# Reordering the first stage of a recurrent layer with routed experts over four engines

### What is the reference?

```python
xn = layernorm(x)
# recurrent branch
u = einsum('btd,edh->ebth', xn, W_in) + b_in            # in_r, in_i, o
nu, theta, gamma = exp(params_log); lam = exp(-nu + 1j*theta)
h = scan(h = lam*h + gamma*(in_r + 1j*in_i)) over t
out = h.real @ W_mid[0] + b_mid[0] - (h.imag @ W_mid[1] + b_mid[1]) + o
y = gelu(out @ w1 + w1_b) @ w2 + w2_b + out
s = layernorm(y)*ln_g + ln_b
# expert branch
e = argmax(xn @ Wg + bg)
f = gelu(xn @ W1[e]) @ W2[e]                            # tanh form of gelu
out = x + s * silu(f)
```

### What does the change do?

Only the order of work and its placement on the engines change; what is computed stays. More rows of blocks 0, 1, 4 and 5 are normalised on ScalarE and GpSimd and none of blocks 0 to 6 on VectorE; over all blocks ScalarE goes from 18 rows to 21, VectorE from 7 to 1, GpSimd from 7 to 10. On GpSimd the constants `place_id` and `fold` are made later, `normalise` of all blocks comes ahead of `gw` and the tables, and `bm` comes ahead of the tables. On ScalarE the square-root table load is called out after block 0. On VectorE the angles come ahead of the second block's statistics, the gate weights' low part `wg_l` after `diag`, and `m_l` ahead of the slots. On TensorE fillers come at the very start, and the wait for `wg_l` moves from ahead of the fillers to ahead of the logits.

```diff
-    ACT_ROWS = (2, 4, 4, 3, 1, 0, 3, 1)
-    DVE_ROWS = (2, 0, 0, 0, 2, 2, 0, 1)
-    POOL_ROWS = (0, 0, 0, 1, 1, 2, 1, 2)
+    ACT_ROWS = (4, 4, 3, 3, 2, 2, 2, 1)
+    DVE_ROWS = (0, 0, 0, 0, 0, 0, 0, 1)
+    POOL_ROWS = (0, 0, 1, 1, 2, 2, 2, 2)
...
-    WARM_FIRST = 16
+    WARM_FIRST = 22
...
# GpSimd
-            G.iota(place_id[:], pattern=[[1, CH], [CH, P]], base=LAST * CH * P, channel_multiplier=0,
-                   allow_small_or_imprecise_dtypes=True)
...
-            link(G.memset(fold[:], 0.0))
-            for a in range(2):
-                ins = G.affine_select(out=fold[:], ...
...
             G.tensor_scalar(glam[:, :, :], pw[:, :, 1, :], pexp[:, 2:3], None, ALU.mult).then_inc(lam_ready, 1)
+            normalise(2)
             normalise(3)
+            link(G.memset(fold[:], 0.0))
+            for a in range(2):
+                ins = G.affine_select(out=fold[:], ...
...
+            for bb in range(4, NB):
+                normalise(bb)
 
             pool.wait_ge(wmid_in, 16)
             G.tensor_scalar(gw[:, 0, :], wm[:, 0, :], pexp[:, 2:3], None, ALU.mult)
...
-            for bb in range(4, NB):
-                normalise(bb)
             pool.wait_ge(gw_ready, 1)
+            link(G.tensor_tensor(bm[:], bmid_c[:, 0:1], bmid_c[:, 1:2], ALU.subtract))
+            G.tensor_tensor(bm[:], bm[:], bin_c[:, 2:3], ALU.add).then_inc(table_bm, 1)
             mark(G.tensor_tensor(vbias[:, 0:2], lamt[:, 0, :, 0], lamt[:, 0, :, 1], ALU.add))
...
             inverse_std(0)
             inverse_std(1)
+            G.iota(place_id[:], ...).then_inc(places_ready, 1)
# ScalarE
             normalise(0)
+            load_table(ACT.Sqrt)
+            deviation(1)
             normalise(1)
-            deviation(1)
             upper_x(0)
             normalise(2)
             deviation(2)
+            normalise(3)
             upper_x(1)
-            normalise(3)
+            S.copy(v_h[:, 0, :, :], wi[:, 0:2, :])
             normalise(4)
-            S.copy(v_h[:, 0, :, :], wi[:, 0:2, :])
+            upper_x(2)
+            normalise(5)
+            deviation(3)
+            upper_x(3)
             act.wait_ge(vT_done, 1)
             S.copy(v_h[:, 1:3, :, :], ps_vT[0][:, :])
             S.copy(v_h[:, 3, :, :], ps_vT[1][:, 0:2 * D]).then_inc(vH_ready, 1)
-            upper_x(2)
-            deviation(3)
-            upper_x(3)
+            normalise(6)
+            normalise(7)
             upper_x(4)
-            normalise(6)
             upper_x(5)
-            normalise(7)
             upper_x(6)
-            upper_x(7)
-
             act.wait_ge(lam_ready, 1)
             act.wait_ge(wmid_in, 16)
...
             carry_parts(1)
             carry_parts(2)
+            upper_x(7)
             carry_parts(3)
+            carry_parts(4)
             act.wait_ge(lgT_done, 1)
             S.copy(lgT[:, :, :], ps_lg[:, :].rearrange("p (j q) -> p j q", j=CH)).then_inc(lgT_ready, 1)
-            carry_parts(4)
# VectorE
             stats(0)
-            stats(1)
 
             dve.wait_ge(exp_ready, 1)
...
             V.tensor_scalar(ang[:, 4:5], ang[:, 3:4], -1.0, TWO_PI / 4, ALU.mult, ALU.add).then_inc(ang_ready, 1)
+            stats(1)
             stats(2)
-            normalise(0)
             stats(3)
-            dve.wait_ge(wgH_ready, 1)
-            lower(wg_l, wg[:].unsqueeze(1).broadcast_to([P, NB, E]), wg_h).then_inc(wgL_ready, 1)
             stats(4)
+            inverse_std(1)
             stats(5)
-            inverse_std(1)
             dve.wait_ge(lam_ready, 1)
...
+            dve.wait_ge(wgH_ready, 1)
+            lower(wg_l, wg[:].unsqueeze(1).broadcast_to([P, NB, E]), wg_h).then_inc(wgL_ready, 1)
             stats(6)
+            inverse_std(2)
             stats(7)
-            inverse_std(2)
             lower_x(0)
-            normalise(4)
             lower_x(1)
-            normalise(5)
...
             carry_weights(3)
+            carry_weights(4)
...
-            carry_weights(4)
+            dve.wait_ge(mH_ready, 1)
+            lower(m_l[:, :, :], ps_m[:, :], m_h[:, :, :])
+            dve.wait_ge(table_bm, 1)
+            V.tensor_tensor_scan(obias[:], ...).then_inc(mL_ready, 1)
 
             dve.wait_ge(count_done, 1)
...
             rotate(0)
-            dve.wait_ge(mH_ready, 1)
-            lower(m_l[:, :, :], ps_m[:, :], m_h[:, :, :])
-            V.tensor_tensor_scan(obias[:], ...).then_inc(mL_ready, 1)
# TensorE
             pe.wait_ge(const_ready, 1)
+            busy(WARM, ps_rt)
             pe.wait_ge(win_in, 16 * 2)
...
-            pe.wait_ge(wgL_ready, 1)
...
             busy(WARM_FIRST, ps_rt)
             transposes(0)
-            busy(WARM_FIRST, ps_rt)
+            busy(WARM, ps_rt)
             transposes(1)
             busy(WARM, ps_rt)
             pe.wait_ge(diag_ready, 1)
             pe.wait_ge(wT_ready, 1)
             v_products(1)
             transposes(2)
+            transposes(3)
             v_products(2)
             v_products(3).then_inc(vT_done, 1)
-            transposes(3)
+            pe.wait_ge(wgL_ready, 1)
             logits(0)
             logits(1)
+            logits(2)
             transposes(4)
-            logits(2)
+            logits(3)
             transposes(5)
-            logits(3)
             transposes(6)
             pe.wait_ge(vL_ready, 1)
             early_sums(0, 0)
+            logits(4)
             transposes(7)
-            logits(4)
             early_sums(0, 1)
...
             logits_by_token()
-            early_sums(0, 3)
 
             pe.wait_ge(gw_ready, 1)
...
+            early_sums(0, 3)
             early_sums(1, 0)
             pe.wait_ge(onehot_ready, 1)
```

More of the change, by code:

```diff
@@ L254, in lru_moe @@
         fold_ready = sem("fold_ready")
+        places_ready = sem("places_ready")
+        table_bm = sem("table_bm")
         lgT_done = sem("lgT_done")
@@ L580, in _ @@
             G.tensor_scalar(glam[:, :, :], pw[:, :, 1, :], pexp[:, 2:3], None, ALU.mult).then_inc(lam_ready, 1)
+            normalise(2)
             normalise(3)
+            link(G.memset(fold[:], 0.0))
+            for a in range(2):
+                ins = G.affine_select(out=fold[:], in_=fold[:], compare_op=ALU.not_equal, fill=1.0,
+                                      base=-2 * E * (NB - 1) - a * E, pattern=[[2 * E, NB], [-1, E]], channel_multiplier=1)
+                if a == 0:
+                    link(ins)
+                else:
+                    ins.then_inc(fold_ready, 1)
+            for bb in range(4, NB):
+                normalise(bb)
             pool.wait_ge(wmid_in, 16)
@@ L605, in _ @@
             pool.wait_ge(decay_ready, 1)
-            mark(G.memset(bk(decay)[:, :, 0:1], 0.0))
-            link(G.tensor_tensor(bm[:], bmid_c[:, 0:1], bmid_c[:, 1:2], ALU.subtract))
-            G.tensor_tensor(bm[:], bm[:], bin_c[:, 2:3], ALU.add).then_inc(table_ready, 1)
+            G.memset(bk(decay)[:, :, 0:1], 0.0).then_inc(table_ready, 1)
             pool.wait_ge(filled, 16 * (RING + 1))
@@ L628, in _ @@
             inverse_std(1)
+            G.iota(place_id[:], pattern=[[1, CH], [CH, P]], base=LAST * CH * P, channel_multiplier=0,
+                   allow_small_or_imprecise_dtypes=True).then_inc(places_ready, 1)
             pool.wait_ge(gate_zero, 16)
@@ L681, in upper_x, with load_table, carry_parts @@
                        ps_x[bb % XB][:, :].rearrange("p (j c) -> p j c", j=CH)).then_inc(xH_ready, 1)
+            def load_table(func):
+                S.activation(unread[:], eps_c[:], func)
+            def carry_parts(l):
+                S.mul(wtmp[:, 0, l - 1, :], wm[:, 1, :], glam[:, 2, l:l + 1])
+                S.mul(wtmp[:, 1, l - 1, :], wm[:, 1, :], glam[:, 1, l:l + 1]).then_inc(wtmp_ready, 1)
             act.wait_ge(eps_ready, 1)
             normalise(0)
+            load_table(ACT.Sqrt)
+            deviation(1)
             normalise(1)
-            deviation(1)
             upper_x(0)
@@ L696, in _ @@
             S.copy(v_h[:, 3, :, :], ps_vT[1][:, 0:2 * D]).then_inc(vH_ready, 1)
-            upper_x(2)
-            deviation(3)
-            upper_x(3)
+            normalise(6)
+            normalise(7)
             upper_x(4)
-            normalise(6)
             upper_x(5)
-            normalise(7)
             upper_x(6)
-            upper_x(7)
             act.wait_ge(lam_ready, 1)
             act.wait_ge(wmid_in, 16)
-            def carry_parts(l):
-                S.mul(wtmp[:, 0, l - 1, :], wm[:, 1, :], glam[:, 2, l:l + 1])
-                S.mul(wtmp[:, 1, l - 1, :], wm[:, 1, :], glam[:, 1, l:l + 1]).then_inc(wtmp_ready, 1)
             carry_parts(1)
             carry_parts(2)
+            upper_x(7)
             carry_parts(3)
+            carry_parts(4)
             act.wait_ge(lgT_done, 1)
             S.copy(lgT[:, :, :], ps_lg[:, :].rearrange("p (j q) -> p j q", j=CH)).then_inc(lgT_ready, 1)
-            carry_parts(4)
```

(21 more changed lines are left out.)

### What did one profiled run look like?

How to read it: one execution, slowest core, us unless ns; L and a number is a source line. 1 busy time by engine, 2 the same in 40 slices (tenths; PEclk the granted TensorE clock), 3 DMA queues, 4 the chain that set the end, 5 groups by cost and what they waited for, 6 DMA issues and landing times.

```text
span 172.2 us, 3949 instructions
## 1 busy us (share of the span) xinstructions
PE 156.8 (91%) x1065; PEld 133.2 (77%) x1065; DVE 117.2 (68%) x406; ACT 89.2 (52%) x194; POOL 101.8 (59%) x174
## 2 busy tenths in 40 slices
PE   0159998999999999999999999999999999899991
PEld 0059877897884356766469999999999999899990
DVE  3999695789999999656576335263656655567744
ACT  3678687310003654264765566676766666574410
POOL 8888678606777777777801778754454455444200
PEclk9999999999999999999999999999999999999999
DMA  5999995000111111114366778788878898974073
GB/s 169 330 309 244 184 312 249 0 0 31 35 63 47 47 47 65 47 63 134 131 169 152 217 222 251 219 235 247 275 221 270 239 281 259 293 219 148 11 241 122
DMA packets 26822, 29.26 MB, mean 170 GB/s; under 512 B 3364, under 2 KB 18597, under 8 KB 26673
## 3 DMA queue, kind: packets, MB, share of 16 engines
q1 hardware_dynamic: 24224, 24.42, 50.5%
q0 software_dynamic: 2144, 4.26, 7.1%
q10 hardware_dynamic: 432, 0.33, 0.6%
HBM read 19.75 MB, written 9.45 MB: 170 GB/s over the span
## 4 chain that ended last, share of the span: by engine, by line
PE 79%; DVE 8%; DMA 5%; ACT 3%; issue 2%; SPq 0%; POOLq 0%; DVEq 0%
PE bank L1396 19%; PE bank L1409 18%; PE bank L1166 6%; PE bank L1168 6%; PE bank L1167 6%; PE bank L1327 4%; PE bank L1318 3%; PE bank L1304 3%; PE bank L1196 3%; DMA xn<-gate_rows 2%; PE bank L1385 2%; PE bank L1207 2%; PE bank L1337 2%; DVE st L836 2%; DMA x_sb<-x_dram 2%
## 5 line engine op out<-in xcount | busy, mean ns | idle before, releaser
L632 POOL DMA_INDIRECT gate_rows<-rot,token x35 | 34.6, 990 | 35.4 <-DVE rot L1099 31.9
L1396 PE MATMUL bank<-xsT,up_t 128*128 128x128 f32 x312 | 41.6, 277 | 0.9 <-DVE token L1087 0.4
L616 POOL DMA_INDIRECT sorted_rows<-xn,slot x32 | 32.6, 1018 | 15.8 <-issue 9.5
L1409 PE MATMUL bank<-down_w,hT 128*128 x312 | 41.2, 275 | 0.0
L1396 PEld LDWEIGHTS bank<-xsT,up_t 128*128 128x128 f32 x312 | 37.9, 192 | 2.0 <-DVE token L1087 1.6
L1409 PEld LDWEIGHTS bank<-down_w,hT 128*128 128x128 f32 x312 | 38.0, 192 | 0.0
L1099 DVE SCALAR_TENSOR_TENSOR rot<-th,bank 128x128 f32<-128x128 f32 x39 | 11.2, 287 | 33.8 <-ACT th L803 33.8
L800 ACT ACTIVATE hT<-bank 128x512 f32<-128x512 f32 x39 | 23.3, 597 | 17.2 <-PE bank L1396 17.2
L739 ACT ACTIVATE blk<-bank,obias 128x512 f32<-128x512 f32 x8 | 5.5, 686 | 24.3 <-PE bank L1304 20.4
L803 ACT ACTIVATE th<-bank 128x128 f32<-128x128 f32 x39 | 10.8, 277 | 14.0 <-PE bank L1409 12.8
L792 ACT ACTIVATE s_sb<-s_sb,fnmr,frstd 128x128 f32<-128x128 f32 x32 | 15.5, 483 | 0.0
(11 more groups left out here) (231 smaller groups left out, 316.1 us busy)
## 6 DMA issues: line engine op xcount, KB each, us to landing
up_t<-w_dram SPq DMA_DIRECT2D x39, 256.0 KB
xs_in<-sorted_rows SPq DMA_DIRECT2D x39, 66.0 KB
sorted_rows<-fill SPq DMA_DIRECT2D x4, 594.0 KB, 10.5
x_sb<-x_dram SPq DMA_DIRECT2D x8, 256.0 KB, 4.3
down_w<-w_dram SPq DMA_DIRECT2D x1, 2048.0 KB, 13.0
xn<-gate_rows SPq DMA_DIRECT2D x8, 256.0 KB, 4.8
out_dram<-x_sb SPq DMA_DIRECT2D x7, 256.0 KB, 3.8
gate_rows<-rot,token POOLq DMA_INDIRECT x35, 4.0
```

The lines of the kernel that those rows point to most:

```text
L616: G.indirect_dma_start(out=xs_dram, out_offset=bass.IndirectOffsetOnAxis(ap=slot[:, n:n + 1], axis=0), in_=xn[:, n, :], in_offset=None).th ...
L632: G.indirect_dma_start(out=gate_dram, out_offset=bass.IndirectOffsetOnAxis(ap=token[:, t:t + 1], axis=0), in_=gate[:, t % GRING, :], in_of ...
L1396: last = mm(ps_up[t % 2][:, c * P:(c + 1) * P], up_t[:, t % URING, c * P:(c + 1) * P], xsT[:, t % 2, :], start=True, stop=True)
L1409: last = mm(dst, hT[:, t % RING, c * P:(c + 1) * P], down_w[:, bass.ds(e + c * D, D)], start=(c == 0), stop=(c == HC - 1))
```

### How fast was the old version?

| what | us |
|---|---|
| median of 3 runs | 173.78 |
| lowest, highest | 173.12, 174.05 |
| the profiled execution's own time | 173.9 |
| its span in the profile | 172.2 |
| TensorE matmul busy | 156.8 (91%) |
| VectorE busy | 117.2 (68%) |
| GpSimd busy | 101.8 (59%) |
| ScalarE busy | 89.2 (52%) |

### What was predicted before the run?

The low part of block 7, the logits' last input, was taken to bound the first 39 us. Its 1.2 us gain, about 1.1 us at the slots, should reach the end: 172.6 us, range 171.5 to 173.9.

### What happened to the run time?

The kernel now needs 1.0% less time.

| | kernel before | changed kernel |
|---|---|---|
| median of 20 runs, us | 173.61 | 171.70 |
| ratio after to before, 95% interval | | 0.9896 [0.9869, 0.9924] |
| profiled execution: own time, us | 173.9 | 170.85 |
| its span, us | 172.2 | 169.1 |
| its mean granted TensorE clock | 1.0 | 0.986 |

The ratio is worth 1.8 us (0.0104 x 173.61). The two profiled executions differ by 3.1 us; single runs of one kernel spread over more than 2 us, and these two lie on opposite sides of their medians, so the ratio is the size to explain. Each ratio leaves out the runs that took over 1.5% longer than the fastest of their kernel, so it need not be the quotient of two medians. The kernel ended faster by over 0.5%, inside the forecast range.

A forecast was written before the change was run, and what follows sets the result against it.

The forecast's parts named there:

- ScalarE's last high part ends 0.5 to 1 us sooner: ScalarE's last copy, ending at 26.06 us: 3.7 us of waits nearly filled, against 1.3 of added rows and 1.2 of scalings.
- the first wait: ScalarE's 1.0 us idle for GpSimd's factors; claimed that the square-root table load falls into it.
- The low part of block 7 gains 1.0 to 1.6 us: Logits' last input, ending at 27.89 us: follows the last copy directly, first carry step's weights being made before; 1.2 us taken.
- Logits, slots and scatter follow rigidly: After the low part: logits, one-hot and counts follow; slots, ready at 38.73 us, and row scatter come about 1.1 us earlier.
- TensorE's transposes come some 2 us sooner and help: TensorE's early transposes: some 2 us sooner, helping fill ScalarE's waits ahead of its last copy.
- The way to the other side: GpSimd normalises ten rows, not seven: blocks 6 and 7 2 us later, end up to 0.9 later, 174.7 us; slower: 0.08.

### Why the time fell by 1.8 us, and the step that was mis-sized

The forecast was 172.6 us in 171.5 to 173.9, a gain of 1.2 us; measured were 171.7 us and a gain of 1.8 (ratio 0.9896, 0.9869 to 0.9924). The direction and the path were right, one term was too small, one was left out, and one reason was wrong.

The main cause: the logits are ready 2.0 us sooner (their products by token start at 27.43 in place of 29.45 us), because ScalarE and VectorE wait less ahead of the last blocks' high and low parts, and the slots, the scatter and the dense work of TensorE follow them. Another 0.3 us comes from M's low part, so that the first expert products start 2.3 us sooner. With ScalarE's two copies of the weight products alone put back ahead of the copy of block 2, ScalarE waited 2.21 us, the logits by token started at 29.25 us, and the kernel took 173.8 us (ratio 1.0026): the whole gain was gone. With ScalarE's scalings alone put back behind the last high part, VectorE waited 1.36 us ahead of the low part, the logits by token started at 28.86 us and the kernel took 172.1 us (ratio 0.9956, against 0.9896). For the copies the time shows that their new place is needed. For the scalings the trace shows it, while the intervals of the two ratios still overlap. The two losses, 1.8 and 1.4 us of the front, come to more than the 2.0 us that were won, and are not to be added.

Point by point:

- **ScalarE's last high part ends 0.5 to 1 us sooner.** Right: 0.91 us, with 21 rows in place of 18, since its idle waits fell from 1.0 + 1.2 + 1.5 us to 0.2 + 0.4. The reason given for the first wait, that the square-root table load falls into it, was wrong. That wait was for GpSimd's factors for block 1, whose four rows are ScalarE's in both kernels. In the changed kernel the factors were ready at 9.30 us, and the two added rows of block 0 kept ScalarE busy to 9.65; the table load came behind them.
- **The low part of block 7 gains 1.0 to 1.6 us, taken as 1.2.** This is the term that was mis-sized: it gained 2.02 us. The forecast saw that the low part would follow the high part directly, but left most of that out of the sum. Before the change it ended 1.83 us after the high part, because VectorE's list held the first carry step's weights ahead of it (0.62 us idle for ScalarE's scalings, 0.53 of work); after it, 0.72. The sum is 0.91 + 1.11 = 2.02. The forecast's own numbers, 0.5 to 1 us and a delay of 1.8 us that falls to one operation of 0.7, add up to 1.6 to 2.1.
- **Logits, slots and scatter follow rigidly.** Nearly: the slots came 2.04 us sooner, the first sorted load 2.8 and the first expert products 2.3. M's low part ran at 31.52 us, inside VectorE's wait for the counts, as forecast. What it saves TensorE was not in the sum: before, TensorE's first load of weights for M's products stood idle 0.39 us for the output bias behind M's low part, and from the logits to the first product with the carry it took 22.14 us, and after the change 21.87. With M's low part alone put back behind the slots it was 22.11; one run of that kernel took 172.78 us, too few for a time.
- **TensorE's transposes come some 2 us sooner and help.** They came 2.4 us sooner for block 0 and 1.7 for block 1, and in the kernel's time it was worth nothing that could be measured: with the wait for the gate weights back ahead of the fillers, TensorE's fillers started 4 us later and the kernel took 171.5 us (ratio 0.9907). In the traces it varies. The logits by token came at 27.39 us with that late start, and at 27.43 in the changed kernel, where the granted clock fell. In the kernel with M's low part alone put back, which is the changed one up to the logits, they came at 26.91; there the granted clock stayed at 1.0, as with the late start, and the earlier start won 0.5 us.
- **The way to the other side, blocks 6 and 7 late by GpSimd's ten rows.** They did not come late: its last row ended at 22.51 us in place of 24.55, because the factors of the last blocks were ready sooner. The tables ended 0.6 us later (33.1 us), where some 2 had been forecast, ahead of the rotation at 36.8.

What stays open: how much of the front's time arrives. The kernel before with three moves (both copies behind block 3, its transposes ahead of two weight products, the last low part ahead of the first carry weights, which serves the same low part as the change's earlier scalings) had its logits 1.6 us sooner and was only 0.4% faster (ratio 0.9960, 0.9923 to 0.9998); with the first two it had them 0.9 us sooner and was not faster (ratio 1.0030). The loss is seen in the expert stage: in the trace with two moves VectorE waited 1.24 us for a load of gate rows and TensorE 0.88 us behind it. It comes in some runs and not in others: of two traces of the kernel with three moves, with the logits at the same time, one lost 1.42 us of TensorE's time in this way and had a span of 172.1 us, the other lost none and had 170.4. TensorE has such waits in three of five traces of the kernel before and its variants, and in one of six of the changed kernel and its variants (the one with the copies put back, 1.10 us). Why the changed kernel has them less often is not shown; the place of one iota on GpSimd, tried both ways, is not the reason. Nor was it tried what the rows moved from VectorE do alone.

### What carries over to other kernels?

Two engines with fixed lists hold each other up where one list has work that depends on a third engine ahead of work that is ready: look for the wait in the middle of a list, not for the busiest engine, and price both sides of it, here the wait for products on ScalarE and the wait for scalings on VectorE. Starting an engine 4 us earlier was worth nothing measurable here, where its inputs came little sooner. And measure a gain at the end, not at the stage: a front that ended 0.9 us sooner was given back more than 100 us later in a wait for a load. One trace is not enough for that, as two traces of one kernel had spans 1.7 us apart, 1.4 of it by such waits.

### What was not expected of the hardware?

TensorE's clock fell in the changed kernel. After its early fillers TensorE waited 1.63 us and 2.03 us for normalised rows, with 14 short matmuls between the waits, and the granted clock then stood near half, which is the 1.2 GHz level, through the first weight products and two blocks' transposes. Windows of 2 us of the changed kernel: length, busy PE, PEld, DVE, ACT and POOL with counts, granted clock, DMA share, GB/s.

```profile
12.00:14.00 2.00, 1.07 (x14) 1.03 (x14) 1.97 (x8) 2.00 (x6) 1.90 (x4) 1.00 1.25 256
14.00:16.00 2.00, 1.87 (x7) 1.41 (x5) 1.93 (x13) 2.00 (x7) 1.63 (x5) 0.56 1.21 234
16.00:18.00 2.00, 2.00 (x11) 1.83 (x10) 1.97 (x10) 2.00 (x6) 2.00 (x3) 0.58 1.22 248
```

There a pair of products with diagonal weights took 1.22 us. In the kernel in which TensorE's fillers wait for the gate weights again, and so start 4 us later, such a pair took 0.65. So in these two traces TensorE's earlier start was more than paid back: the products ended at 19.66 us, and with the late start at 19.21. With the late start TensorE had stood idle for 4.02 us in one piece and then worked on without a gap, and the granted clock was 1.0 in each window from 12 to 18 us. The granted clock does not show every slow stretch, though. Timeline of TensorE with the late start, two rows of ten equal fillers, both in windows at 1.0:

```profile
13.10 1.27 PE L1175 MATMUL bank<-ones_b 128*128 128x128 bf16 x10
...
14.97 0.72 PE L1175 MATMUL bank<-ones_b 128*128 128x128 bf16 x10
```

The durations of equal work have to be read beside it. Nor is the fall the same in each run: of the changed kernel's 20 runs the three with the lowest mean clock (0.977 and 0.98) had spans of 170.2 to 170.6 us, the eight at 1.0 spans of 168.8 to 170.0. The Trainium skill, in the page "TensorE: Matmul & The Clock Gate", section "What's actually happening", states that a gate passes half or all of the clock by how busy TensorE has lately been, and that the moment of the change varies from run to run. The traces agree with the two levels (0.50 in windows of the changed kernel with the iota early, and 1.0), and the changed kernel's runs had mean clocks between 0.977 and 1.0.

GpSimd stood idle 1.25 us with no semaphore to wait for, always ahead of the same one of its gate scatters, in every trace of the kernel before and its small variants, and in no trace of the changed one and its variants. What it was, and whether the time felt it, is not shown.
